# Requests for a pair's sides ahead of the late half panels' transfers

**Profile.** How to read it: one execution, slowest core, us unless ns; L and a number is a source line. 1 busy time by engine, 2 the same in 40 slices (tenths; PEclk the granted TensorE clock), 3 DMA queues, 4 the chain that set the end, 5 groups by cost and what they waited for, 6 DMA issues and landing times.

```text
span 435.0 us, 6769 instructions
## 1 busy us (share of the span) xinstructions
PE 391.6 (90%) x2457; PEld 353.8 (81%) x2457; DVE 309.0 (71%) x514; ACT 171.2 (39%) x254; POOL 117.6 (27%) x162
## 2 busy tenths in 40 slices
PE   7899999999999999999947895995958959899995
PEld 7778878888888888888837894995958959799994
DVE  1777988877576999576527992957919669598843
ACT  1655454423444454343035353261522605435430
POOL 1156656422342354232002040130300402121301
PEclk9999999999999999999986998796997989999999
DMA  7999664673557776777599029267292482948001
GB/s 236 339 341 305 218 191 142 196 230 127 197 172 243 259 223 227 243 256 233 205 250 240 11 64 230 96 179 189 82 227 99 135 209 87 243 126 220 18 33 50
DMA packets 69009, 80.15 MB, mean 184 GB/s; under 512 B 6256, under 2 KB 55280, under 8 KB 68976
## 3 DMA queue, kind: packets, MB, share of 16 engines
q1 hardware_dynamic: 68976, 79.72, 62.7%
HBM read 58.72 MB, written 20.97 MB: 183 GB/s over the span
## 4 chain that ended last, share of the span: by engine, by line
PE 65%; DMA 12%; DVE 8%; SPq 7%; issue 5%; ACT 1%; POOL 1%; POOLq 0%; DVEq 0%; ACTq 0%
PE ps L564 19%; PE ps L566 19%; PE ps L565 19%; DMA a<-turned_rows 6%; DMA turned_rows<-turned 5%; SPq L416 4%; PE ps L600 3%; SPq L400 3%; DVE turned L989 2%; PE ps L608 2%; DVE s L1077 2%; DMA store<-adj 1%; PE ps L570 1%; POOL store L515 1%; DVE xy L1097 1%
## 5 line engine op out<-in xcount | busy, mean ns | idle before, releaser
L564 PE MATMUL ps<-store_lo,ring 128*128 128x256 f32 x328 | 98.0, 299 | 26.0 <-DVE xy L1097 26.0
L565 PE MATMUL ps<-store_lo,ring 128*128 128x256 f32 x328 | 97.0, 296 | 0.0
L564 PEld LDWEIGHTS ps<-store_lo,ring 128*128 128x128 f32 x328 | 67.7, 206 | 27.1 <-DVE a_r L1084 24.9
L564 PE MATMUL ps<-u_hi,w_hi 128*128 128x512 f32 x176 | 69.6, 396 | 0.0
L565 PE MATMUL ps<-u_lo,w_hi 128*128 128x512 f32 x176 | 68.5, 389 | 0.0
L566 PE MATMUL ps<-u_hi,store_lo 128*128 128x512 f32 x176 | 68.5, 389 | 0.0
L989 DVE STREAM_TRANSPOSE turned<-strips 128x512 f32<-128x512 f32 x54 | 54.3, 1087 | 19.2 <-DMA turned_rows<-turned 18.8
L565 PEld LDWEIGHTS ps<-store_lo,ring 128*128 128x128 f32 x328 | 67.6, 206 | 0.0
L829 ACT ACTIVATE ring<-a 128x1024 fp32r<-128x1024 f32 x32 | 33.7, 1055 | 65.5 <-DMA a<-turned_rows 47.0
L551 POOL TENSOR_SCALAR minus_mean<-mean_var 128x1 f32<-128x1 f32 x14 | 15.5, 1106 | 143.2 <-DVE mean_var L1107 143.2
L829 ACT ACTIVATE ring<-s 128x1024 fp32r<-128x1024 f32 x24 | 25.4, 1059 | 54.1 <-PE ps L566 51.0
(11 more groups left out here) (124 smaller groups left out, 836.4 us busy)
## 6 DMA issues: line engine op xcount, KB each, us to landing
a<-turned_rows SPq DMA_DIRECT2D x128, 128.0 KB, 3.8
strips<-adj SPq DMA_DIRECT2D x108, 128.0 KB, 3.0
turned_rows<-turned SPq DMA_DIRECT2D x27, 512.0 KB, 3.7
u_x<-x SPq DMA_DIRECT2D x16, 256.0 KB, 4.6
xy<-x SPq DMA_DIRECT2D x16, 256.0 KB, 2.9
out<-xy SPq DMA_DIRECT2D x16, 256.0 KB, 4.3
lots_s<-adj SPq DMA_DIRECT2D x13, 256.0 KB, 4.4
col_slot<-adj SPq DMA_DIRECT2D x6, 448.0 KB, 7.0
```

The costliest lines, as they stand in the source:

```text
L564: nc.tensor.matmul(out_, hi, mov_hi, start=first, stop=False, skip_group_check=onto)
L565: nc.tensor.matmul(out_, hi, mov_lo, start=False, stop=False, skip_group_check=onto)
```

**Old kernel.**

| | before |
|---|---|
| median of 3 runs | 439.4 us (437.96 to 441.69) |
| the profiled execution | 436.9 us, span 435.0 us |
| PE busy | 391.6 us (90%), 2457 matmuls |
| DVE busy | 309.0 us (71%) |
| ACT busy | 171.2 us (39%) |
| POOL busy | 117.6 us (27%) |
| DMA queue of the transfers | 79.72 MB, 62.7% of 16 engines |
| mean granted TensorE clock | 0.955 |
| chain that ended last | PE 65%, DMA 12%, DVE 8%, SyncE's queue 7%, issue 5% |

**Computes.**

```python
def adjacent_mat(adj):                       # inside the reference
    adj = adj + jnp.eye(adj.shape[0], dtype=adj.dtype)
    deg = jnp.sum(adj, axis=1)
    dinv = jnp.where(deg > 0, deg ** (-0.5), 0.0).astype(adj.dtype)
    return dinv[:, None] * adj * dinv[None, :]

def reference(x, adj):                       # x: 2048 x 512, adj: 2048 x 2048, float32
    y = adj @ adjacent_mat((adj + adj.T) * 0.5)
    y = y @ x
    return _layernorm(x + y, axis=-1)
```

**Modification.** In the first stage one half panel fewer is turned (LATE 26 instead of 27). In the loop over the pairs, SyncE issues the next pair's sides first, then the outputs and x, and then stores the turned late half panel and asks for the strips of the next. VectorE turns a late half panel behind the fourth product of a pair instead of the seventh. The first pair's a11 and a21 lie where the two strips buffers were, and a22 where one of the turned buffers was; a11 and a21 are asked for before the last stores of turned panels are waited for. ScalarE's and VectorE's orders ahead of the first pair follow: the high part of side 0 comes behind the z of panel 9, and the sum of a21 and a22 behind the low part of a11.

```diff
-    HALVES = [2, 3, 2, 2, 2, 3, 3, 3, 2]
-    LATE = 27
+    HALVES = [2, 3, 2, 2, 2, 2, 3, 3, 2]
+    LATE = 26
...
         sides = [
-            {"a11": early_at, "a21": early_at + SLOT, "a22": early_at + 2 * SLOT, "s1": early_at + 3 * SLOT,
+            {"a11": early_at + SLOT, "a21": early_at + 2 * SLOT, "a22": early_at, "s1": early_at + 3 * SLOT,
...
                 keep_turned(h)
             for e in range(2):
+                sp.wait_ge(s_kept[e], 32)
+            load_side(0, "a11")
+            load_side(0, "a21")
+            for e in range(2):
                 sp.wait_ge(s_kept[e], 16 * ((LATE + 1 - e) // 2))
-            for name in ("a21", "a22", "a11"):
-                load_side(0, name)
+            load_side(0, "a22")
             sp.wait_ge(s_u8, 1)
             load_side(0, "a12")
             load_x(0)
             sp.wait_ge(s_mm, len(REST))
+            load_strips(LATE)
             for i in range(PAIRS):
-                h = LATE + i
-                if h - 1 >= LATE and h - 1 < 2 * NB:
-                    keep_turned(h - 1)
-                if h < 2 * NB:
-                    load_strips(h)
                 if i + 1 < PAIRS:
                     for e in range(2):
                         if 2 * i + 4 > LATE // 2:
...
                 if i + 1 < PAIRS:
                     load_x(i + 1)
+                if LATE + i < 2 * NB:
+                    keep_turned(LATE + i)
+                if LATE + i + 1 < 2 * NB:
+                    load_strips(LATE + i + 1)
...
             for n in range(2, len(REST) - 2):
                 rest_high(n + 2)
                 z_after(n)
+            z_after(len(REST) - 2)
             side_high(0)
-            z_after(len(REST) - 2)
...
-            side_sum(0, 0)
             z_after(len(REST) - 2)
             dve.wait_ge(s_u8, 1)
+            side_low(0)
+            side_sum(0, 0)
             side_sum(0, 1)
-            side_low(0)
             side_low(1)
...
                     add_product(i, s)
-                    if s == 6 and turns:
+                    if s == 3 and turns:
                         turn_some(1)
```

**Estimate beforehand.** TensorE was taken to set the end in the eight pairs, waiting on VectorE's additions. Minus 27 us in the pairs and 5 us at the start summed to minus 32: 407 us, range 401 to 420.

**Effect.** Run time went down by 9.0%.

| | before | after |
|---|---|---|
| median | 438.68 us, 4 runs (436.24 to 441.69) | 399.58 us, 4 runs (398.68 to 399.94) |
| ratio | | 0.9103, 95% interval 0.9042 to 0.9163 |
| the profiled execution | 436.9 us, span 435.0 us | 399.59 us, span 397.8 us |
| PE busy | 391.6 us (90%) | 381.8 us (96%) |
| DVE busy | 309.0 us (71%) | 312.4 us (79%) |

The kernel became 39.1 us faster by the medians, 37.2 us by the two traced spans. Code lines of the kernel after stand three higher: L567 to L569 are the matmuls (L564 to L566 before), L1100 VectorE's addition (L1097), L1080 its sums of sides (L1077).

The account below looks back on a forecast made before the run.

Parts of the forecast that it names:

- the place: In the pairs, VectorE stops at the next a21 and a22 sum; TensorE waits 26.0 us in six waits, five this kind.
- the gain in the pairs: From the first pair's third product to the last product: 31 us on offer less 4 us left, minus 27 us.
- the mover: SyncE's new order gives every pair early sides: a21 asked for once strips are issued, a22 at the pair's end.
- 31 us on offer: In the pairs, 240.3 to 426.7 is 186 us; 54 products at 2.88 us are 155.
- The reserve: In the pairs, 4 us left because the mid pair turn keeps VectorE at about 18.6 of 20.2 us.
- The clock: Behind each stall in the pairs, 51 matmuls busy 8.13 us where 6 would do: 2 us lost.
- The start: Before the first pair, a11 comes first: 5 us earlier, of the 7.2 us wait and the wait behind it.
- The other side: Mid pair turns and transfers delay VectorE and a22; 6 us waits return in six pairs, 446 us; slower overall 0.02.

Follow-up runs that it names:

- the first pair's part alone: Kernel before with only the first pair's places, requests and ScalarE's and VectorE's orders ahead of it changed; 435.27 us, ratio 0.9904.

**Why the prediction missed: the place was right, the gain in the pairs sized too small, the mover misnamed.**

**Where the time went: right.** The forecast saw that the pairs lost their time to a stall at the sum of the next pair's a21 and a22, whose requests came too late, and that this would vanish. That is the main cause of the outcome. The sides are the operands of a pair, which SyncE reads back from device memory. Before the change, five waits of TensorE, 24.0 us in all, lay there; after it there is none. SyncE's program is one sequence, and the sides stood behind the store of a half panel that VectorE turned only at the pair's end. With the turn moved from the seventh product to the fourth, and nothing else, the kernel takes 404.8 us instead of 438.5 us: 33.8 of the 39.1 us. With the whole change in place and only this line put back it takes 443.3 us.

The Trainium skill's page "DMA: Bandwidth & Descriptors" says, in "Anatomy of one DMA — SWDGE (gpsimd) path", that "any semaphore wait happens on the issuing sequencer before dispatch". The traces agree for SyncE's requests: before the change its queue waited 61.3 us, in five waits, for a turned half panel, and each wait held the sixteen requests of the next sides, which didn't need that half panel.

**What moved the sides: misnamed.** The prediction said that the new order of requests gives every pair its early place. By the program, the rewritten loop of SyncE issues the same requests in the same order as the old one; it only starts the cycle at another point. The turn alone brings the gain without the new loop (404.8 us), and the new loop without the turn brings nothing (443.3 us). A real reordering also works: with the turn left at the pair's end, but the next sides issued ahead of the store of the half panel, the kernel took 406.2 us. There one wait of 3.7 us was left, where the last half panel still had to be stored first. So the cost was in what SyncE waited for ahead of the sides, and not in the 2 us of VectorE's turn at the border of two pairs.

**The gain in the pairs: mis-sized, and this is the step that failed.** The forecast had 31 us on offer in the pairs, kept 4 back because VectorE would be busy 18.6 of 20.2 us, and so took 27 us. By the traces the stretch from the first product's addition to the last's became 31.6 us shorter with the whole change, and 33.5 us with the turn alone. Both terms were wrong:

- The loss was counted too small. The forecast took 54 products of 2.88 us from the 186 us between the third product's start (240.4) and 426.7. But at 426.6 the last product only starts: the stretch holds 53 products, 152.6 us, and 33.6 us were on offer.
- The reserve was not needed. VectorE's busy time was right (18.7 of 20 us), and yet TensorE was busy 20.00 of 20 us with 169 matmuls. Behind a turn, which takes 1.9 us, the next addition began 1.7 us after its product's end; TensorE needed that product's bank (the place where its sums are built up) again only a product later, 2.9 us. An engine at 93% that is late by less than that costs nothing here.

With both put right the forecast's own sum would have been 439.4 - 33.6 - 5 = 400.8 us.

**The clock: right.** Behind each stall TensorE ran for a while at a granted clock of half, the 1.2 GHz of its two levels, with matmuls every 0.21 us and not every 0.12 us. The forecast took 2 us for each. The five stalls cost 33.5 us, of which 24.0 us are waits; the other 9.5 us are 1.9 us a stall. 83 matmuls at 0.21 us make up 7.6 us of them; the rest was not followed further.

The Trainium skill's page "TensorE: Matmul & The Clock Gate", in "Wait — 56ns, not 53.3ns?", gives the start-to-start time as columns over 1.2 GHz on a cold array, and columns over 2.4 GHz plus 2.5 ns on a warm one. For 256 columns this is an estimate of 213 and 109 ns. The trace agrees with the first (0.21 us) and has 0.12 us for the second, so the trace's number is used.

**The start: right in size.** 5 us were forecast from a11 coming first, and 5.6 us were measured. But the forecast gave it all to the first pair's order. By the traces some 4 us come from that order, and about 2 us from turning one half panel fewer ahead of it, counted from the kernel with the turn alone moved, which began 0.7 us later than before; so the total agrees in part by luck. The wait of 7.2 us for the first low part went to zero, but the one at the third product grew from 2.0 to 6.2 us: that product is built up in the bank of the first, whose addition stands in VectorE's order behind the sums, z and the last low part. Behind this wait the first pair ran for a while at the lower clock (0.66 granted from 230 to 240 us), which it had not done before (1.00 from 240 to 250 us), and lost 1.9 us. That is why the pairs became 31.6 and not 33.5 us shorter; the forecast had no such term.

**The other side and the range.** The rival, that mid pair turns delay VectorE until waits of 6 us return, would have given 446 us; no such wait appeared. The gain was off by 7 us (39.1 against 32): 4.6 from the pairs (31.6 against 27), 0.6 from the start, and about 1.9 because the two traced executions, on the first of which the sum was built, differ by 37.2 us and the medians by 39.1 us. The measured 399.6 us lies 1.4 us under the range's lower end, 401 us.

**What to carry to other kernels.**

Where one engine issues all transfers in program order, ask for each request what the one ahead of it waits for: a request that has all it needs is still held by its neighbour's wait, and the cure may lie on another engine, which has to make the neighbour's data earlier. Write a rewritten loop out for a few iterations before you cost it; a mere rotation of its body leaves the order of requests as it was. Count the items in a stretch from the start of the first to the end of the last before you take their time from it; one product too many hid 2.9 us here. An engine in series is costed by how late its result may come, not by its busy share: don't subtract a reserve for an engine at 93% unless a row shows who would wait.

**What the runs showed that was not expected.**

- The stalls' price in the pairs was two fifths above their waits: 33.5 us for 24.0 us of waits.
- An earlier start can be paid for in clock: with the whole change the first addition came 6.3 us earlier than with the turn alone, but the traced span was only 4.4 us shorter.
- The first stage's last turn began at 210.36, 211.06 and 213.74 us in three traces (before, the turn alone, the first pair's part alone) of programs that ask for the same work up to there. The times of before spread over 6 us (436.54 to 442.53 in 15 runs), those of after over 1.3 us (398.68 to 399.94 in 4). Whether the stalls in the pairs pass on such differences was not tried.
- Issuing one 128 KB request of a side takes 0.43 to 0.48 us of SyncE's time, so the sixteen of a pair take 7.7 us even where nothing waits: more than a third of a pair of 20 us.
